# Graph attention, edge phase: messages multiplied by softmax weights that stay in PSUM, with the order of one slot's work changed on VectorE and ScalarE

### Which function is being tuned?

```
Q, K, V = h @ Wq, h @ Wk, h @ Wv                 # split into 8 heads of 32
score = einsum('ehd,ehd->eh', K[src], Q[dst]) / sqrt(32) + edge_bias
m     = segment_max(score, dst)
ex    = exp(score - m[dst]);  denom = segment_sum(ex, dst)
out   = segment_sum((ex / denom[dst])[:, :, None] * V[src], dst)
```

### Which lines change?

- `messages` no longer reads the weights from the last columns of `rows` in SBUF; it reads them from `ps_back` in PSUM. ACT's copy into `rows` stays, since the scatter sums the weights too.
- `ps_back` moves from bank 7 into the last 128 columns of bank 6, whose first 264 columns the second half of the scatter uses. New waits keep two engines from being in that bank at once: `messages` waits for the whole scatter of the quad before; PE's transpose back waits for the last messages of the chunk before and for an add 1; the second half of the scatter in a chunk's last quad waits for ACT's copy of the next chunk's weights.
- ACT does `hot_from` before `hot_of` in a slot, where it was last.
- DVE's order in a slot becomes multiply, score (now of the quad one slot older), peaks, rescale, reduce, add 0, within, chain, messages, add 1, and last `targets`, the register load for the next slot's adds. `rescale` uses those registers and loads none.

```diff
-        ps_turn, ps_back = pb[:, 7, 0:P], pb[:, 7, P:2 * P]
+        ps_turn, ps_back = pb[:, 7, 0:P], pb[:, 6, 512 - P:512]
...
             def scatter(q):
                 x_hot.done(e, q)
                 x_msg.done(e, q)
+                if q % CHQ == 0:
+                    x_weight.done(e, q // CHQ)
                 for j in range(2):
                     x_add.free(e, 2 * q + j, 2)
+                    if j == 1 and q % CHQ == CHQ - 1 and q < QUADS - 1:
+                        x_weight.done(e, q // CHQ + 1)
...
+                    if g:
+                        x_msg.done(e, g * CHQ - 1)
+                        x_add.done(e, 2 * (g * CHQ - 1) - 1)
                     e.transpose(ps_back, expo[:, 0:P], ident[:]).then_inc(x_back.sem, 1)
...
+                if at_quad(n + 1 - LAG_B) is not None:
+                    hot_from(n + 1 - LAG_B)
                 if at_quad(n + 1) is not None:
                     hot_of(n + 1)
...
-                if at_quad(n + 1 - LAG_B) is not None:
-                    hot_from(n + 1 - LAG_B)
...
             def messages(q):
-                g = q // CHQ
+                g, s = divmod(q, CHQ)
                 x_weight.done(e, g)
+                if q:
+                    x_sum.done(e, 2 * q - 1)
                 e.wait_ge(s_kv[q % ROW_RING], 16 * QUAD * (q // ROW_RING + 1))
                 vals = rows[:, q % ROW_RING, :, D:2 * D].rearrange("p k (h d) -> p k h d", h=HEADS)
-                e.tensor_tensor(vals, vals, rows[:, q % ROW_RING, :, 2 * D:ROW].unsqueeze(3)
-                                .to_broadcast([P, QUAD, HEADS, HD]), ALU.mult).then_inc(x_msg.sem, 1)
+                weights = ps_back[:, s * QUAD * HEADS:(s + 1) * QUAD * HEADS].rearrange("p (k h) -> p k h", h=HEADS)
+                e.tensor_tensor(vals, vals, weights.unsqueeze(3).to_broadcast([P, QUAD, HEADS, HD]), ALU.mult)\
+                    .then_inc(x_msg.sem, 1)
+
+            def targets(q):
+                for k, w in enumerate(win.load(q)):
+                    ats[2 * q + k] = w
 
             def add(q, j):
                 i = 2 * q + j
-                if j == 0:
-                    for k, w in enumerate(win.load(q)):
-                        ats[2 * q + k] = w
...
-                at = win.load(g * CHQ)[0]
-                to = acc[:, bass.ds(at, AW)]
+                to = acc[:, bass.ds(ats[2 * g * CHQ], AW)]
...
             for n in range(SLOTS + 1):
                 if at_quad(n - 1) is not None:
                     multiply(n - 1)
+                if at_quad(n - 2) is not None:
+                    score_of(n - 2)
...
-                if at_quad(n - LAG_B - 1) is not None:
-                    add(n - LAG_B - 1, 0)
                 if at_quad(n - 1) is not None:
                     reduce(n - 1)
                 if at_quad(n - LAG_B - 1) is not None:
-                    add(n - LAG_B - 1, 1)
+                    add(n - LAG_B - 1, 0)
...
                     messages(n - LAG_B)
-                if at_quad(n - 1) is not None:
-                    score_of(n - 1)
+                if at_quad(n - LAG_B - 1) is not None:
+                    add(n - LAG_B - 1, 1)
+                if at_quad(n - LAG_B) is not None:
+                    targets(n - LAG_B)
```

### What did one profiled run look like?

How to read it: one execution, slowest core, us unless ns; L and a number is a source line. 1 busy time by engine, 2 the same in 40 slices (tenths; PEclk the granted TensorE clock), 3 DMA queues, 4 the chain that set the end, 5 groups by cost and what they waited for, 6 DMA issues and landing times. The chain is left out here.

```text
span 5732.1 us, 88189 instructions
## 1 busy us (share of the span) xinstructions
PE 4447.3 (78%) x19043; PEld 2953.2 (52%) x19043; DVE 4741.9 (83%) x15281; ACT 3300.4 (58%) x8844; POOL 3436.1 (60%) x3363
## 2 busy tenths in 40 slices
PE   7997777777777776549388888888888888886997
PEld 3444444444444444425266666666666666664555
DVE  6888999999999995452599999999999999994664
ACT  3887777777777772003266666666666666662222
POOL 2004777777777777740477777777777777770000
PEclk9999999999999998769699999999999999998999
DMA  5333333333333333353366666666666666662000
GB/s 170 129 127 110 105 106 105 106 105 106 106 104 105 105 104 106 105 115 131 106 195 190 193 191 192 192 191 193 194 192 194 192 195 191 193 178 67 8 9 30
DMA packets 349148, 778.95 MB, mean 136 GB/s; under 512 B 76927, under 2 KB 179926, under 8 KB 348628
## 3 DMA queue, kind: packets, MB, share of 16 engines
q0 software_dynamic: 214080, 658.04, 40.8%
q1 hardware_dynamic: 129138, 111.40, 6.2%
q10 hardware_dynamic: 5410, 3.83, 0.2%
HBM read 691.39 MB, written 81.59 MB: 135 GB/s over the span
## 5 line engine op out<-in xcount | busy, mean ns | idle before, releaser
L1353 POOL DMA_INDIRECT big<-kv_table,walk_s x1664 | 1819.6, 1094 | 548.8 <-issue 461.9
L692 POOL DMA_INDIRECT big<-xt_table,big x1616 | 1543.2, 955 | 535.2 <-issue 492.9
L701 ACT ACTIVATE walk_s<-walk_s,big 128x128 bf16<-128x128 bf16 x4704 | 1497.8, 390 | 418.1 <-DVE walk_s L966 393.8
L839 PE MATMUL pb<-big,walk_s 128*128 128x256 f32 x3232 | 1028.3, 414 | 239.2 <-issue 133.5
L1385 PE MATMUL pb<-big,early 128*128 128x264 f32 x3328 | 908.7, 420 | 288.6 <-ACT early L1439 206.7
L1385 PEld LDWEIGHTS pb<-big,early 128*128 128x128 f32 x3328 | 637.9, 200 | 446.2 <-ACT early L1439 233.5
L1006 DVE TENSOR_TENSOR node_a<-node_a,pb 128x256 f32 x1616 | 662.1, 410 | 246.4 <-PE pb L839 236.6
L1373 PE MATMUL pb<-node_a,hot_t 128*128 x3328 | 842.8, 398 | 4.4 <-DVE big L1486 4.2
L839 PEld LDWEIGHTS pb<-big,walk_s 128*128 128x128 f32 x3232 | 618.0, 207 | 376.5 <-issue 158.6
L766 PE MATMUL pb<-walk_s 128*128 128x384 bf16 x1568 | 531.3, 339 | 348.0 <-ACT walk_s L701 315.1
L1425 ACT ACTIVATE early<-pb,neg_p 128x512 bf16<-128x512 f32 x416 | 285.8, 687 | 862.6 <-PE pb L1364 852.0
(11 more groups left out here) (275 smaller groups left out, 5582.6 us busy)
## 6 DMA issues: line engine op xcount, KB each, us to landing
xt_table<-big SPq DMA_DIRECT2D x98, 512.0 KB, 2.9
big<-kv_table,walk_s POOLq DMA_INDIRECT x1664, 3.7
big<-xt_table,big POOLq DMA_INDIRECT x1616
pens<-pen_table SPq DMA_DIRECT2D x832, 12.1 KB
kv_table<-big SPq DMA_DIRECT2D x49, 256.0 KB, 2.0
x_store<-big SPq DMA_DIRECT2D x49, 128.0 KB, 2.0
big<-in_x POOLq DMA_DIRECT2D x48, 128.0 KB, 3.3
big<-in_x SPq DMA_DIRECT2D x6, 1024.0 KB, 11.4
```

Source lines behind the costliest of these rows:

```text
L692: e.indirect_dma_start(sum_rows[:, q % SUM_ROWS, k, :], None, xt_table, bass.IndirectOffsetOnAxis(ap=idx_all[:, i:i + 1], axis=0))\
L701: ins = e.activation(hot_v[:, t % SORT_HOTS, v, :], hot_q[:, t % SORT_HOTS, :], ACT.Copy, scale=byte[:, t:t + 1])
L839: e.matmul(pb[:, SUM_AT + i % SUM_BANKS, 0:D], sum_hot[:, i % SUM_HOTS, :], sum_rows[:, q % SUM_ROWS, k, :], start=True, stop=True).then_i ...
L1353: e.indirect_dma_start(rows[:, q % ROW_RING, k, 0:2 * D], None, kv_table, bass.IndirectOffsetOnAxis(ap=src_i[:, i:i + 1], axis=0))\
```

### How fast was the old version?

| | |
|---|---|
| Median of 3 runs | 5738.48 us (5736.12 to 5741.18) |
| Profiled execution | 5733.86 us, span 5732.1 us |
| Mean granted TensorE clock | 0.936 of full speed |
| Busy over the span | PE 78%, DVE 83%, ACT 58%, POOL 60% |
| Edge phase, first gather to last add | 2819 to 5193 us |

### What happened to the run time?

Run time went down by 3.5%.

The kernel after the change takes 5534.44 us (median of 4 runs, 5530.44 to 5537.82), the kernel before 5737.3 us in the same comparison: ratio 0.9647, 95% interval 0.963 to 0.9663. The profiled execution fell from 5733.86 to 5530.44 us: 203 us, where the prediction said 79. The sign was right, the size was not.

A forecast was written before the change was run, and what follows sets the result against it. DVE and PE were taken to set the pace, POOL just keeping up. 21.6 - 1.07 + 0.4 = 20.9 us a chunk, with low clock at 1.4 us per 39, gave -76, drain -3: 5655 us, range 5580 to 5736.

The forecast's parts named there:

- Messages kept their duration: DVE's messages with weights in PSUM: same duration expected, from multiply's 1212 ns against 1210; no gain taken.
- the gathers: On POOL, gathers no longer held up by messages: 0.95 to 1.0 us on the mean.
- POOL was room and not gain: Faster gathers put POOL at 20.0 us a chunk; by itself worth at most 3.5 us of waits.
- The issue wait: DVE's bare register load behind `peaks`, ahead of add 0, moves behind add 1 under messages: -0.45 us a chunk.
- add 0's waits: On DVE, reduce in front removes add 0's wait for rescale, -0.22, and for the scatter's first half, -0.40 us a chunk.
- ACT's order: The scatter's one-hot earlier on ACT gives nothing by itself; `hot_of` 2 us later costs nothing.
- Rivals 2, 3 and 4: Gathers stay slow: 5734, chance 0.06; low clock in every chunk: 5745, 0.06; register load exposed before multiplies: 5780, 0.08.
- Rival 1: Transpose and scatter fit into slack, chunk 20.5 us, and busier PE sees fewer low stretches: 5580 us, chance 0.12.
- The low clock: PE's low-clock stretches stay at one in 39 us, each costing 1.4 us after the change.
- The transpose-back chain: Slot 3's transpose waits for add 1, delaying scatter and take_q 0.86 us; slot 1's multiply waits: +0.4 us a chunk.
- The savings on DVE: DVE's new order at full clock removes the register load's wait and add 0's waits: -1.07 us a chunk.
- The drain: The last eight slots, with messages ahead of add 1, give some 0.4 us each: -3 us.

The follow-up runs named there:

- a2: The kernel before with weights read from PSUM, the new bank and the three new waits, but the old orders on DVE and ACT: 5738.44 us, ratio 1.0004.
- a1: The kernel after with messages reading the weights from the SBUF copy again, all orders and waits kept: 5731.98 us, ratio 0.9998.
- d1: The kernel after with add 0 ahead of reduce again, the register load staying in its new place: 5609.63 us, ratio 0.9769.
- c2: The kernel after with the register load back ahead of add 0 and inside rescale: 5542.77 us, ratio 0.9663.
- a3: The kernel after with ACT's old order, the scatter's one-hot last in a slot: 5538.13 us, ratio 0.9658.
- b2: a2 plus filler matmuls on PE that nobody reads, two in slot 3 and three in slot 1: 5663.57 us, ratio 0.9863.
- c1: The kernel after with PE's small `ps_grow` matmul moved behind the two new waits of slot 3: 5589.13 us, ratio 0.9739.
- d2: The kernel after with add 1 directly behind add 0, ahead of messages: 5719.6 us, ratio 0.9963.
- b1: The kernel before with two filler matmuls in slot 3, between the transpose back and the scatter: 5741.85 us, ratio 1.0014.
- d3: The kernel after with score back at the slot's end, behind add 1: 5546.33 us, ratio 0.9675.
- e1: The kernel after with `peaks`' steps spread between slot 3's score, reduce and add 0, and slot 1's add 0 between `within`'s scans: 5507.66 us, ratio 0.9604.

### Why was the prediction wrong?

*Right.* Messages kept their duration; the gathers went to 951 ns; POOL was room and not gain (a2 gives nothing, a1 shows what is lost without the room). The issue wait went (d1: the move of the load is enough; c2: so is the reduce in front), add 0's waits too. ACT's order is worth nothing (a3). Rivals 2, 3 and 4 fell: multiply waits for no gather, the low clock is rare, and no idle gap stands in front of a multiply. Rival 1, with 0.12, named both things that happened, and even its 5584 was too slow.

*The sum, term by term.* b2 splits the gain: from a2 to b2 (the low clock alone) 75 us, from b2 to after (mostly DVE's order at full clock) 129 us, together the 204 us (81 and 124 us by the ratios). The prediction had -0.67 us a chunk at full clock and a low clock that stayed.

- *The low clock: the step that failed most.* "With one in 39 us" took the rate of before over to the kernel after, as though the stretches came by time. They come behind PE's pauses (b2, c1, d1, d2), and the same reordering that helps DVE shortens those: PE's idle time fell from 4.03 to 3.02 us a chunk, and the stretches from 51 to 4. It was not the pauses in slot 3, in which most stretches began: those before the change add up to 0.37 + 1.33 = 1.70 us, those after to 0.82 + 1.00 = 1.82. What went are pauses elsewhere, most of all one in slot 1, where PE's matmuls for `chain` waited for `within`: 88.3 us in 93 times before, 4.4 us in all after (rows below). The prediction had the low clock cost 0.83 us a chunk before and 0.78 after; measured 0.77 and 0.07. That is about 0.65 us a chunk, 66 us of the 124 missed.
- *The transpose-back chain, +0.4, measured +0.1.* The mechanism held: PE waits for add 1, and take_q is late in slot 1. But it let the scatter start only when the transpose's 0.33 us were over; in the rows the scatter starts 0.14 us behind the transpose's start, under its 0.30 us (0.14 is the median of 95 chunks too), and so 0.29 us behind add 1, not 0.56. That is 0.3 us a chunk, 31 us.
- *The savings on DVE, -1.07, measured about -1.3.* Starts averaged over the full-clock chunks (35 before, 85 after): from the last operation of `peaks` to the next 0.72 to 0.20 (-0.52, forecast -0.45); behind `rescale` 0.38 to 0.08 (-0.30, forecast -0.22); multiply to the next in slots 0 and 2 1.35 to 1.13 each (-0.44, forecast -0.40). Three small misses in one direction, 0.19 us, and some hundredths that the full-clock chunks leave for the small steps: some 0.25 us, 25 us.

The pause in slot 1, before (a wait, 2900 to 5000 us) and after (the group, with the idle time before it as the last number, 2900 to 4850 us):

```profile
PE pb L1404 <- DVE big L1534: 88.3, 93, 1.5
...
L1408 PE MATMUL pb<-carries,ident 8*8 8x34 f32 x190 | 21.4, 193 | 4.4
```

The three terms make 122 of the 124 us missed; since the last holds a remainder, the close fit is no proof of its own. The drain was not taken apart.

*What stays open.* Which pauses bring the low clock. In the table the stretches mostly rise with PE's idle time a chunk, but b1 and c1 have the same and 35 and 16 stretches, d3 and d1 nearly the same and 6 and 20, and e1, with less idle time than after (2.61 us), has 10 stretches against 4. The longest single pause doesn't order them either: 1.2 us in d2 (45 stretches), 1.1 in after (4), 2.3 in c1 (16). Nor do slot 3's pauses alone: most stretches begin there in every kernel that has some, b1 apart, and yet these pauses are no shorter after the change. The runs show that pauses bring it and filling them removes it, not by what rule.

### What carries over to other kernels?

When two engines go at the same pace, an edit to either shows nothing; look for the pair of edits, and test each half alone before dropping it. A rate of low TensorE clock read from a trace is no constant: ask what the edit does to TensorE's pauses, and price the low clock at none as well as at the old rate. On a full VectorE, what is worth moving is any operation that stands directly behind its own source: put independent work between them, large or small.

### What did the runs show of the hardware that was not expected?

- A DVE operation on 1024 elements per partition with both operands in SBUF holds up most indirect gathers that begin under it until the operation ends (in a1 288 of 355, which end 0.81 to 0.83 us behind it whenever they began, where an undisturbed gather takes 0.95; the seven that began in its first 0.04 us were not held; longest gather 2.09 us in a1, 1.14 after); with one operand in PSUM it does not, at the same duration.
- Matmuls that nobody reads made a kernel faster: five more a chunk of 400 ns each took the low stretches from 51 to 0 and 75 us off the time (a2 to b2; 81 us by the ratios).
- An operation that needs the result of the one directly in front on DVE, and waits for it by a counter, starts about 0.1 us later than one that doesn't: 1.25 against 1.13 behind a multiply, 0.20 against 0.10 behind a small one. An add that waits for the add in front loses more: 0.68 against 0.40.
